# Mixture of experts in one launch: routed output rows scattered to places of their own and summed at the end, in place of accumulating scatters

## What was changed

Two accumulators of 8192 rows are replaced by one array `yk` of 8 x 8192 rows, one for each token and rank. The rank of an expert among the eight of its token is found in the routing by a running count, and each scattered row carries, for every expert, the place that its output will have (the row grows from 292 to 320 floats). The expert pass picks weight and place together and scatters its output rows plainly. The clearing of the accumulators is gone. The last pass reads eight rows a token and sums them: three of four token groups on VectorE in one reduction, the fourth on GpSimd by three additions of halves. The diff, cut to its core:

```diff
-TRASH = TOPK * P
+FIRST = TOPK
 PAGE = 2 * BLK
-RW = D + E + 4
-WCOL, IDCOL = D, D + E
+RW = D + 2 * E
+WCOL, TOCOL = D, D + E
 NTILE = 160
-SPARE = TRASH + NTILE * PAGE
+SPARE = FIRST + NTILE * PAGE
...
-            def clear_acc(b):
-
-                for k in range(2):
-                    sp.dma_start(d["acc"][k][bass.ds(b * BLK, BLK)].rearrange("(p a) n -> p (a n)", p=P),
-                                 zero[:, :]).then_inc(acc_zero, 16)
...
-                nc.vector.tensor_copy(hrow[u][:, :, IDCOL:IDCOL + 1].bitcast(I32), idf[:, :].unsqueeze(2))\
-                    .then_inc(rowed, 1)
-                dve.wait_ge(rowed, at(b * ROWED + 3))
-                nc.vector.tensor_scalar_add(idf[:, :], idf[:, :], float(T)).then_inc(rowed, 1)
...
-                        nc.vector.match_replace(rest[:, t, :], top[:, t, :], aff[:, t, :], 0.0).then_inc(routed, 1)
+                        nc.vector.match_replace(rest[:, t, :], top[:, t, :], aff[:, t, :], -1.0).then_inc(routed, 1)
                     ready(2 + 2 * TT)
-                    nc.vector.tensor_tensor(sel[:, :, :], aff[:, :, :], rest[:, :, :], ALU.subtract)\
+                    dve.wait_ge(placed, at(b * PLACED))
+                    nc.vector.tensor_scalar(msk[:, :, :], rest[:, :, :], 0.0, None, ALU.is_lt).then_inc(placed, 1)
+                    dve.wait_ge(placed, at(b * PLACED + 1))
+                    dve.sem_inc(settled, 1)
+                    nc.vector.tensor_tensor_scan(rank[:, :, :].rearrange("p t e -> p (t e)"), ones[:, :],
+                                                 msk[:, :, :].rearrange("p t e -> p (t e)"), 0.0, ALU.mult, ALU.add)\
+                        .then_inc(placed, 1)
+                    nc.vector.tensor_tensor(sel[:, :, :], aff[:, :, :], msk[:, :, :], ALU.mult)\
...
+                    dve.wait_ge(placed, at(b * PLACED + 2))
+                    nc.vector.tensor_tensor(hrow[u][:, :, TOCOL:TOCOL + E], rank[:, :, :],
+                                            idf[:, :].unsqueeze(2).to_broadcast([P, TT, E]),
+                                            ALU.add).then_inc(rowed, 1)
+                    dve.wait_ge(rowed, at(b * ROWED + 4))
+                    nc.vector.tensor_scalar_add(idf[:, :], idf[:, :], float(TOPK * T)).then_inc(rowed, 1)
...
-                        d["acc"][j % 2], bass.IndirectOffsetOnAxis(ap=ids[j][:, t:t + 1], axis=0),
-                        y[j][:, t, :], None, compute_op=ALU.add).then_inc(added[j % 2], 16)
+                        d["yk"], bass.IndirectOffsetOnAxis(ap=ids[j][:, t:t + 1], axis=0),
+                        y[j][:, t, :], None).then_inc(added[j % 2], 16)
...
-                nc.vector.tensor_tensor(chosen[j][:, :, :], xr[j][:, :, WCOL:WCOL + E],
-                                        mine[j][:, :].unsqueeze(1).to_broadcast([P, TT, E]), ALU.mult)\
+                nc.vector.tensor_tensor(chosen[j][:, :, :, :], xr[j][:, :, WCOL:WCOL + 2 * E]
+                                        .rearrange("p t (k e) -> p t k e", k=2),
+                                        mine[j][:, :].unsqueeze(1).unsqueeze(1).to_broadcast([P, TT, 2, E]), ALU.mult)\
                     .then_inc(selected, 1)
                 dve.wait_ge(selected, at(n + 1))
-                nc.vector.tensor_reduce(weight[j][:, :], chosen[j][:, :, :], mybir.AxisListType.X, ALU.add)\
+                nc.vector.tensor_reduce(weight[j][:, :, :], chosen[j][:, :, :, :], mybir.AxisListType.X, ALU.add)\
                     .then_inc(picked, 1)
 
-            def name(n, j, uses):
-
-                dve.wait_ge(x_in[j], dma_at(uses))
+            def name(n, j, odd):
+
+                dve.wait_ge(picked, at(n + 1))
                 dve.wait_ge(landed, at(n - 3))
-                nc.vector.tensor_copy(ids[j][:, :].unsqueeze(2), xr[j][:, :, IDCOL:IDCOL + 1].bitcast(I32))\
-                    .then_inc(named, 1)
+                if j % 2 == 0:
+                    nc.vector.tensor_copy(ids[j][:, :], weight[j][:, :, 1]).then_inc(named, 1)
+                else:
+                    nc.vector.tensor_scalar(spare[:, :], weight[j][:, :, 1], float(TOPK * B * T), float(BLK),
+                                            ALU.is_ge, ALU.mult).then_inc(aside, 1)
+                    dve.wait_ge(aside, at(odd + 1))
+                    nc.vector.tensor_tensor(ids[j][:, :], weight[j][:, :, 1], spare[:, :], ALU.add).then_inc(named, 1)
...
-                for k in range(2):
-                    sp.dma_start(acc[k][u][:, :, :], d["acc"][k][bass.ds(b * T, T)]
-                                 .rearrange("(t p) n -> p t n", p=P)).then_inc(acc_in[u], 16)
+                sp.dma_start(yk[u][:, :, :], d["yk"][bass.ds(b * (TOPK * T), TOPK * T)]
+                             .rearrange("(t p k) n -> p t (k n)", p=P, k=TOPK)).then_inc(acc_in[u], 16)
...
-                    nc.gpsimd.tensor_tensor(both[u][:, :, :], acc[0][u][:, :, :], acc[1][u][:, :, :],
-                                            ALU.add).then_inc(merged, 1)
+                    src = yk[u][:, TT - 1, :]
+                    for k, (dst, src) in enumerate(((half[:, :], src), (quarter[:, :], half[:, :]),
+                                                    (both[u][:, TT - 1, :], quarter[:, :]))):
+                        width = TOPK * D >> (k + 1)
+                        pool.wait_ge(merged, at(3 * b + k))
+                        nc.gpsimd.tensor_tensor(dst, src[:, 0:width], src[:, width:2 * width],
+                                                ALU.add).then_inc(merged, 1)
...
-                dve.wait_ge(merged, at(b + 1))
+                dve.wait_ge(acc_in[u], dma_at(ACC_LOADS * n))
+                dve.wait_ge(totalled, at(2 * b - 2))
+                nc.vector.tensor_reduce(both[u][:, 0:BY_DVE, :], yk[u][:, 0:BY_DVE, :]
+                                        .rearrange("p t (k n) -> p t n k", k=TOPK), mybir.AxisListType.X, ALU.add)\
+                    .then_inc(gathered, 1)
+                dve.wait_ge(gathered, at(b + 1))
                 dve.wait_ge(scale_done, at(2 * b))
                 for i in range(2):
                     two = slice(2 * i, 2 * i + 2)
+                    if i:
+                        dve.wait_ge(merged, at(3 * b + 3))
...
-        d["acc"] = [dram(f"acc{k}", (B * T + BLK, D)) for k in range(2)]
+        d["yk"] = dram("yk", (B * T * TOPK + 2 * BLK, D))
...
-    a["idc"] = (p[:, None] + P * np.arange(TT)[None, :]).astype(np.float32)
+    a["idc"] = (TOPK * p[:, None] + TOPK * (P - 1) * np.arange(TT)[None, :] - 1).astype(np.float32)
```

More of the change, by code:

```diff
@@ L1042, in build_post @@
         best = sb("po_best", [P, TT, TOPK])
-        trash = sb("po_trash", [P, TOPK])
+        rank = sb("po_rank", [P, TT, E])
         idx = [sb(f"po_idx{u}", [P, TT, TOPK], I32) for u in range(2)]
         idf = sb("po_idf", [P, TT])
-        zero = sb("po_zero", [P, BLK * D // P])
         fill, page, last, owner = d["fill"], d["page"], d["last"], d["owner"]
@@ L1070, in build_post @@
         row_in = [sem("po_row_in0"), sem("po_row_in1")]
-        const_set, cleared, acc_zero = sem("po_const_set"), sem("po_cleared"), sem("po_acc_zero")
+        const_set, cleared = sem("po_const_set"), sem("po_cleared")
         rowed, placed, ranked = sem("po_rowed"), sem("po_placed"), sem("po_ranked")
@@ L1076, in build_post @@
         ROUTED = 2 + 2 * TT + 5
-        ROWED, PLACED = 5, 25
-        CONSTS = 6
+        ROWED, PLACED = 5, 26
+        CONSTS = 5
         CTX = 3 * DC
@@ L1085, in _ @@
                         h_turned, modulated, scored, biased, exped, routed, w_turned, w_out, rowed, placed, ranked, landed],
-                   x1_stored + [h_stored, w_stored, acc_zero] + row_in)
+                   x1_stored + [h_stored, w_stored] + row_in)
             def load_ctx(b, u):
@@ L1121, in _ @@
             sp.dma_start(tril[:, :], d["tril"]).then_inc(const_set, 16)
-            sp.dma_start(trash[:, :], d["trash"]).then_inc(const_set, 16)
             sp.dma_start(idf[:, :], d["idc"]).then_inc(const_set, 16)
@@ L1143, in _ @@
             after_projection(0, 0)
-            sp.wait_ge(cleared, 2)
-            clear_acc(B)
             with sp.Fori(0, B // 2) as bb:
@@ L1148, in _ @@
                     b = bb * 2 + u
-                    clear_acc(b)
                     sp.wait_ge(modulated, at(DC * b + DC))
@@ L1159, in _ @@
                 sp.wait_ge(s, dma_at(B))
-            sp.wait_ge(acc_zero, dma_at(2 * (B + 1)))
             for u in range(2):
@@ L1184, in scatter @@
                     pool.wait_ge(rowed, at(b * ROWED + ROWED))
-                    pool.wait_ge(placed, at(b * PLACED + 20))
+                    pool.wait_ge(placed, at(b * PLACED + 21))
                     pool.sem_inc(settled, 1)
@@ L1243, in _ @@
             nc.vector.memset(ones[:, :], 1.0).then_inc(cleared, 1)
-            nc.vector.memset(zero[:, :], 0.0).then_inc(cleared, 1)
             nc.vector.memset(fill[:, :], float(BLK)).then_inc(power_set, 1)
```

(56 more changed lines are left out.)

## The program it belongs to

```python
logits = jnp.dot(x, Wr) + br
aff = jax.nn.sigmoid(logits)
top_v, top_i = jax.lax.top_k(aff, K)                       # K = 8 of 32
top_w = top_v / (jnp.sum(top_v, axis=-1, keepdims=True) + 1e-09)
w_full = jnp.zeros((T, e_total)).at[jnp.arange(T)[:, None], top_i].set(top_w)
shared = jnp.dot(silu(jnp.dot(x, Wg_s) + bg_s) * (jnp.dot(x, Wu_s) + bu_s), Wd_s) + bd_s
gate = silu(jnp.einsum('th,ehi->eti', x, Wg) + bg[:, None, :])
up = jnp.einsum('th,ehi->eti', x, Wu) + bu[:, None, :]
down = jnp.einsum('eti,eih->eth', gate * up, Wd) + bd[:, None, :]
routed = jnp.einsum('te,eth->th', w_full, down)
return shared + routed                                     # then x + gb * this
```

## The kernel as it stood

| what | value |
| --- | --- |
| time, median of 3 | 5148.38 us |
| time of the profiled execution | 5141.04 us |
| its span | 5139.2 us |
| TensorE busy | 4011.4 us (78%) |
| GpSimd busy | 2637.6 us (51%) |
| VectorE busy | 2497.3 us (49%) |
| ScalarE busy | 2425.2 us (47%) |
| granted TensorE clock, mean | 0.856 |
| pass after attention | from 2800 us |
| padding rows, before the first expert tile | 3575 to 3634 us |
| expert tiles' additions (GpSimd) | 3656.5 to 4900.8 us |
| last pass | 4909 us to the end |

### Its profile

How to read it: one execution, slowest core, us unless ns; L and a number is a source line. 1 busy time by engine, 2 the same in 40 slices (tenths; PEclk the granted TensorE clock), 3 DMA queues, 4 the chain that set the end, 5 groups by cost and what they waited for, 6 DMA issues and landing times. The chain is left out here.

```text
span 5139.2 us, 88265 instructions
## 1 busy us (share of the span) xinstructions
PE 4011.4 (78%) x23281; PEld 2875.3 (56%) x23281; DVE 2497.3 (49%) x6102; ACT 2425.2 (47%) x4369; POOL 2637.6 (51%) x2297
## 2 busy tenths in 40 slices
PE   5776999999999999999997544331577777777745
PEld 4554666565666666666664544331466666666634
DVE  3663444444444444444443554541455555555545
ACT  0333656666566665666664000000455555555511
POOL 0004434343344333443432477775488888888844
PEclk7897989999899998999998555565798989888967
DMA  4798999999999999999998455554898999989966
GB/s 124 239 313 234 276 274 280 277 284 277 276 278 277 279 278 276 282 278 280 279 279 247 166 200 199 202 197 169 246 199 190 196 195 194 196 189 197 196 191 215
DMA packets 906854, 1210.97 MB, mean 236 GB/s; under 512 B 79288, under 2 KB 761689, under 8 KB 906684
## 3 DMA queue, kind: packets, MB, share of 16 engines
q1 hardware_dynamic: 789900, 1049.80, 67.0%
q0 software_dynamic: 116736, 160.51, 16.6%
q10 hardware_dynamic: 176, 0.20, 0.0%
HBM read 623.48 MB, written 586.73 MB: 235 GB/s over the span
## 5 line engine op out<-in xcount | busy, mean ns | idle before, releaser
L858 DVE CUSTOM_DVE_ANT_0 at_scores<-at_bS,at_CS 128x512 f32<-128x512 f32 x1030 | 712.1, 691 | 1220.4 <-PE at_bS L917 1217.9
L1645 POOL DMA_INDIRECT acc<-sx_y,sx_ids x640 | 1035.3, 1618 | 303.4 <-issue 195.9
L814 ACT ACTIVATE at_probs<-at_scores,at_negmax 128x512 f32<-128x512 f32 x1030 | 744.0, 722 | 876.8 <-DVE at_negmax L858 872.6
L787 POOL TENSOR_TENSOR at_tri_val<-at_tri,at_genC 128x384 f32<-128x384 f32 x260 | 216.5, 833 | 1391.0 <-DVE at_genC L847 1390.8
L961 PE MATMUL at_bX<-at_probsT,at_val 128*32 128x256 f32 (+1 forms) x4096 | 651.4, 397 | 4.6 <-ACT at_probsT L822 3.4
L926 PE MATMUL at_bT<-at_ident,at_probs 128*128 128x128 f32 x4112 | 636.2, 279 | 0.0
L822 ACT ACTIVATE at_probsT<-at_bT 128x512 f32<-128x512 f32 x1028 | 598.8, 582 | 0.0
L1188 POOL DMA_INDIRECT rows<-po_hrow,po_idx x512 | 509.6, 995 | 154.4 <-issue 153.5
L1814 PE MATMUL sx_px<-sx_ident,sx_xr 128*128 128x128 f32 x1296 | 226.1, 322 | 412.7 <-DVE sx_xlo L1735 271.6
L917 PE MATMUL at_bS<-at_ident,at_PS 128*128 128x128 f32 x2575 | 521.7, 302 | 0.0
L926 PEld LDWEIGHTS at_bT<-at_ident,at_probs 128*128 128x128 f32 x4112 | 498.0, 144 | 0.4 <-issue 0.4
(11 more groups left out here) (277 smaller groups left out, 7446.0 us busy)
## 6 DMA issues: line engine op xcount, KB each, us to landing
scrC<-at_genC SPq DMA_DIRECT2D x260, 512.0 KB, 4.8
scrP<-at_genP SPq DMA_DIRECT2D x260, 512.0 KB, 5.6
sx_xr<-rows SPq DMA_DIRECT2D x164, 584.0 KB, 5.3
at_CS<-scrC SPq DMA_DIRECT2D x518, 160.0 KB, 3.2
at_PS<-scrP SPq DMA_DIRECT2D x518, 160.0 KB, 3.7
at_CS<-scrC SPq DMA_DIRECT2D x259, 256.0 KB, 3.5
at_PS<-scrP SPq DMA_DIRECT2D x259, 256.0 KB, 4.2
sx_raw<-in_wexp SPq DMA_DIRECT2D x164, 385.0 KB, 6.2
```

What stands on the lines that cost most here:

```text
L814: nc.scalar.activation(probs[t % 2][:, :], scores[t % 2][:, :], ACT.Exp, bias=negmax[:, qb:qb + 1], scale=-1.0).then_inc(exped, 1)
L858: nc.vector.tensor_tensor_reduce(out=scores[t % 2][:, :], in0=b_S[t % 2][:, :], in1=CS[n % NB][:, qb, :], scale=-SCALE, scalar=BIG, op0=AL ...
L1645: nc.gpsimd.indirect_dma_start(d["acc"][j % 2], bass.IndirectOffsetOnAxis(ap=ids[j][:, t:t + 1], axis=0), y[j][:, t, :], None, compute_op= ...
```

## Timing with the edit

New time over old: 0.962, so faster.

The changed kernel takes 4948.36 us (median of 4 runs, 4944.09 to 4976.09) against 5147.3 us (4 runs): ratio 0.962, 95% interval 0.9573 to 0.9666. The profiled executions span 5139.2 and 4945.3 us.

| stretch | before, us | after, us | difference |
| --- | --- | --- | --- |
| start to the routing pass's first load | 2801.6 | 2796.5 | -5.1 |
| to the last scatter of rows | 761.0 | 761.0 | 0.0 |
| to the first output scatter (padding, first tile) | 93.9 | 96.0 | +2.1 |
| first to last output scatter, 160 tiles | 1244.3 | 918.3 | -326.0 |
| to the last pass's first load | 8.4 | 9.0 | +0.6 |

What follows compares the result with a forecast made beforehand. GpSimd's accumulating scatters were taken to pace the expert tiles. From 5148 us, minus 320 for tiles, plus 75 for the last pass and 5 for padding, came 4908 us; predicted 4905 us, range 4810 to 5000.

Steps and rivals of the forecast that it cites:

- the plain price: Expert tiles: a scatter without the addition costs GpSimd 995 ns instead of 1618 ns, so GpSimd needs 5.2 us a tile.
- The pace of the tiles: Pass over the experts' tiles: 5.75 us a tile, 2.0 us less than before, saving 320 us over 160 tiles.
- The allowance of half a microsecond: Expert tiles: four units with needs near each other make a tile 5.75 us, where GpSimd alone needs 5.2 us.
- TensorE's 5.1 us: Expert tiles: TensorE's unhindered rate, from transposes of two successive tiles that start 5.1 us apart.
- The DMA engines over the tiles: Expert tiles: plain scatters cost 1.5 us and loads 3.3 us, so DMA needs 4.8 us a tile and allows the pace.
- The last pass, mis-sized: Last pass: 19 us a block instead of 14 us, 305 us in all against 230 us, 75 us more.
- VectorE's sum: Last pass: summing three quarters of each block adds some 6.5 us to VectorE's 8 us.
- The loads: Last pass: each block moves 6.0 MB in all, which takes 18 us at 331 GB/s of full occupancy.
- VectorE's work: Last pass: some 6.5 us of sum on top of 8 us stays below the 18 us of transfers a block.
- The padding rows: Padding ahead of the tiles: wider rows add 5 us.
- The routing pass: Routing pass: stays bound by GpSimd's 512 scatters, whatever happens to the clearing.
- The way to the other side: Tiles fall only to 7 us, last pass needs 27 us a block: about 5230 us; slower by over 1% given 0.02.

## Afterwards

### Why the prediction was right, and where it was not

**The cause of the gain.** Over the experts' tiles the kernel before was paced by GpSimd's own time for four accumulating scatters a tile. With these scatters made plain and nothing else changed, the kernel took 4803.15 us against 5144.79 us, 342 us less, and a scatter fell from 1554 to 960 ns in the median. That alone could still have been the DMA engines' work, which falls with the addition too. But with only half the bytes of each row added, and the DMA engines' share down from 0.92 to 0.74, a scatter still took GpSimd 1555 ns and the kernel 5133.91 us. The prediction named GpSimd as the pace-setter and took the plain price from the pass before it, where the same instruction without the addition ran in 995 ns on average. That carried over: 1042 ns.

**The pace of the tiles.** It was forecast at 5.75 us a tile and 320 us saved; it was 5.75 us and 326 us. The floor was read as 5.2 us for GpSimd and 5.1 us for TensorE, with half a microsecond for engines so near to each other. After, GpSimd's four scatters and gaps of 0.30 us between them make 5.37 us, TensorE's busy time is 5.3 us and VectorE's 4.6 us a tile, where 5 us was forecast. Of the last 0.4 us, about 0.3 us are some twenty longer gaps of GpSimd's, up to 6 us each, which the trace puts down to no other unit (519 issue gaps took 204 us where 0.30 us each makes 156 us), and the rest are its waits for other units. Why those gaps are longer was not isolated. The allowance of half a microsecond came out, but it was a judgement and no sum. TensorE's 5.1 us was read from two tiles at the start of the pass; over the tiles of the kernel before it was busy 6.0 us a tile, at a granted clock of 0.90. With 6.0 us of it a tile could not have taken 5.75 us: as TensorE's waits went, its clock rose to 0.99 and its busy time fell to 5.3 us. The prediction doesn't weigh the clock, so on this point its number held partly by luck.

**The DMA engines over the tiles.** Forecast: 4.8 us a tile, no limit. Measured: 0.82 of 5.75 us, 4.7 us.

**The last pass, mis-sized.** It was forecast to grow by 75 us, to 305 us; it grew by 135 us, to 364.6 us. Four steps were off:
- VectorE's sum was put at 6.5 us. It took 10.72 us. Summed over neighbouring floats the same reduction took 6.54 us, so the estimate was that of a contiguous read, and the actual one steps 1 KB between the addends.
- The loads were put at 18 us a block and need 16.0 us, the block's time with the sum left out. The rate of 331 GB/s of full occupancy came from a pass that reads mostly rows of 1 KB; with the long rows of `yk`, of which 4 MB landed in 13.1 us, the DMA engines moved 386 GB/s of full occupancy. That the row length is the cause was not tested.
- VectorE's work was taken to stay hidden below the loads. It doesn't (it was busy 18.1 us a block): a buffer is reloaded only when its block's output is ready. Even with a sum of 6.54 us, just what was forecast, the block took 17.90 us against the 16.0 us that the loads need, and with the sum of 10.72 us it took 20.36 us. That the block was forecast at 19 us, so near to this, is luck: the loads were put too high, the sum and what it adds to them too low.
- The pass was counted as 16 blocks and no more. 16 blocks of 20.36 us are 326 us, and the other 39 us of the pass are its filling and draining, more than the 22 us that the price of a block was off by in 16 of them. The pass before had 21 us of that kind in its 230 us (16 blocks of 13.07 us are 209 us). The first reload comes 43.6 us after its start (4580.7 to 4624.3 us), where it was 25.8 us before, as the first 4 MB have to land and be summed; and after the last output the loads for two blocks that never come are still waited for, 15.6 us against 8.1 us.

**The rest.** The padding rows were forecast at 5 us more; the stretch that holds them grew by 2.1 us. The routing pass was forecast unchanged, with the clearing gone; it was, to 0.1 us, since its 512 row scatters stand 0.30 us apart before and after.

**The way to the other side** (about 5230 us, with tiles that fall only to 7 us and a last pass of 27 us a block) did not open: they came to 5.75 and 20.36 us. The total (4905 us forecast, 4948 us measured) lies in the range because the larger term was right. The last pass alone is 60 us above its forecast; the tiles (6 us), the padding rows (3 us) and the passes ahead of the routing (5 us in the profiled executions, not the change's doing) took a little of that back.

### What to carry to other kernels

When GpSimd issues indirect DMAs back to back, count instructions times their price and the gap between them, and look for the same instruction without its extra operation elsewhere in the trace: that row is the price after the change. Work moved to a later pass is to be costed there by the access pattern that it will have, and with the pass's filling and draining, since a pass of 16 blocks with large loads has one slow start and, if its prefetch doesn't stop, one slow end: 39 of 365 us here. Where a buffer is reloaded only after its block is finished, compute that comes after the landing adds to the block even while the DMA engines look nearly full (a share of 0.86 here).

### What the runs showed that was not expected

- An accumulating indirect DMA of 128 rows costs GpSimd 1554 ns in the median with rows of 1024 bytes and 1555 ns with 512 bytes, a plain one 960 ns.
- The addition costs the DMA engines three times as much as the plain scatter: 1.00 us against 0.34 us of all sixteen for 128 rows of 1 KB, and 0.65 us for rows of 512 bytes (33.8% of 800 us over 418 scatters), so that half the bytes save only a third. The packets go the same way: 144 an instruction with the addition (85,016 over 591; 60,224 over 418 at half the bytes), 48 without (28,366 over 591). That fits 16 small packets and one for each added row, or one for every four plain rows. The Trainium skill, DMA: Bandwidth & Descriptors, section "SWDGE vs HWDGE vs iDMA", has packets of 4096 bytes or less as preferred; four rows of 1 KB agree with that. The routing pass's plain scatters go beyond it: with rows of 1168 bytes they too had 48 packets an instruction (19,920 over 415), so four rows make 4.7 KB. Why an added row doesn't share a packet was not tested.
- A VectorE reduction of 6144 float32 a partition took 10.72 us with a step of 1 KB between addends and 6.54 us with neighbouring ones.
- As TensorE's share over the tiles rose from 77% to 93%, its granted clock rose from 0.90 to 0.99, near the upper of its two levels (2.4 GHz), and the same work kept it busy 5.3 instead of 6.0 us a tile. A busy time read at a lower granted clock is not yet the engine's floor. In the last pass, where its share fell from 64% to 42%, it fell from 0.76 to 0.67.
